# The second layer's experts: one unrolled stream of 64 tiles of 512 slots in place of four looped passes

### What does this kernel compute?

```python
cap = int(K * CAP_FACTOR * ((T + E - 1) // E))      # 1024; E, K, H = 8, 2, 512
scores = jax.nn.softmax(xt @ wg, axis=-1)
gates_k, idx_k = jax.lax.top_k(scores, K)
...
disp = disp.at[idx_k.reshape(-1), loc_c.reshape(-1)].add(contrib)
h = jax.nn.relu(jnp.einsum('ecd,edh->ech', disp, w1) + b1[:, None, :])
out = jnp.einsum('ech,ehd->ecd', h, w2) + b2[:, None, :]
gathered = out[idx_k, loc_c]
y = jnp.einsum('tk,tkd->td', gates_k * valid, gathered)
```

### What does the change do?

The weights of all 8 experts (4 MB) are loaded in the last block of the attention, and are split by ScalarE and VectorE, one expert at a time (128x1024), in the block in which GpSimd sends the last rows to their slots. The opening block, the four passes and the closing block become one block without a loop: all 8 slot loads are issued at its head, and 16 units of 512 slots, each of four hidden tiles of 128x512, run as one stream. A tile's down product is issued three tiles after its hidden product. GpSimd cuts the low part of one tile in four, between two pairs of a unit's four sends; the sends of a unit are issued two units later, the last two units' after the loop. The number of sends (64) stays.

```diff
+            b1 = sb("b1", [P, E1, HT], stack=own)
+            b2 = sb("b2", [P, E1], stack=own)
+            slot_junk = sb("slot_junk", [P, E1, ST], stack=own)
+            E_COLS = 2 * HID
+            own.enter_context(nc.sbuf_tensor("expert_place", [P, 2 * E1 * E_COLS], F32, side="right"))
+            E_HIGH_AT = MEMORY_END - 4 * E1 * E_COLS
+            E_AT = E_HIGH_AT - 4 * E1 * E_COLS
+            w_raw, w_low = [at(f"expert_{n}", [P, E1, 2, HID], dt, E_AT) for n, dt in (("raw", F32), ("low", F32R))]
+            w_high = at("expert_high", [P, E1, 2, HID], F32R, E_HIGH_AT)
+            expert_weights = ctx.enter_context(nc.semaphore("expert_weights"))
...
+                                for dst, n in ((b1, "b1"), (b2, "b2"), (slot_junk, "slot_junk")):
+                                    whole = t[n].rearrange("p (e n) -> p e n", n=ST) if n == "slot_junk" else t[n]
+                                    sp.dma_start(dst[:], whole).then_inc(expert_weights, 16)
+                                for e in range(E1):
+                                    sp.dma_start(w_raw[:, e, 0, :], t["w1"][e]).then_inc(expert_weights, 16)
+                                    sp.dma_start(w_raw[:, e, 1, :].rearrange("p (j d) -> p j d", d=P),
+                                                 t["w2"][e].rearrange("(j p) d -> p j d", p=P)).then_inc(expert_weights, 16)
...
+                        for e in range(E1):
+                            dve.wait_ge(S["t_w_high"], e + 1)
+                            minus_high(dve, w_low[:, e], w_raw[:, e], w_high[:, e]).then_inc(S["t_w_low"], 1)
...
+                        act.wait_ge(expert_weights, 16 * (3 + 2 * E1))
+                        for e in range(E1):
+                            act.activation(w_high[:, e], w_raw[:, e], ACT.Copy).then_inc(S["t_w_high"], 1)
...
-            def send_outputs(pool, i, to, tiles=range(ST)):
-                for n in tiles:
-                    pool.indirect_dma_start(outs_dram, bass.IndirectOffsetOnAxis(ap=to[i][:, n:n + 1], axis=0),
-                                            slot_out[i][:, n, :], None).then_inc(outs_sent, 16)
...
-                    @block.gpsimd
-                    def _(pool):
-                        pool.wait_ge(S["targets"], 2)
-                        if not first:
-                            pool.wait_ge(S["out_copied"], 1)
-                            send_outputs(pool, 1, targets, range(ST // 2))
-                        cut_hidden(pool, 0, 1)
-                        if not first:
-                            send_outputs(pool, 1, targets, range(ST // 2, ST))
-                        cut_hidden(pool, 1, 0)
-                        pool.wait_ge(S["out_copied"], 1 if first else 2)
-                        send_outputs(pool, 0, targets)
-                        pool.wait_ge(outs_sent, (e0 + 1) * (16 * ST))
-                S.end()
...
-            assert HT == 4 and E1 >= 4 and ST * P == 2 * BANK
-            expert_pass(0, True, False)
-            with nc.Fori(1, E1 // 2 - 1) as e2:
-                expert_pass(e2 * 2, False, False)
-            expert_pass(E1 - 2, False, True)
...
+            UNIT_TILES = BANK // P
+            HALF_UNITS = E1 * (ROOM // BANK)
+            HID_TILES = HALF_UNITS * HT
+            LAG, HID_RING, PART_RING, SENT_RING = 3, 3, 4, 3
+            Y0, SLOTS_BANK, OUT_BANK = 4, 6, 7
+            assert HT == 4 and ROOM == 2 * BANK
+            slots_raw = [sb(f"slots_raw{e}", [P, ST, ROW], stack=own) for e in range(E1)]
+            slotsT = [[sb(f"slotsT{i}{h}", [P, BANK], F32R, stack=own) for h in range(2)] for i in range(2)]
+            hid = [sb(f"hid{i}", [P, BANK], stack=own) for i in range(HID_RING)]
+            hid_parts = [[sb(f"hid_parts{i}{h}", [P, BANK], F32R, stack=own) for h in range(2)] for i in range(PART_RING)]
+            outT = [sb(f"outT{i}", [P, BANK], stack=own) for i in range(2)]
+            slot_out = [sb(f"slot_out{i}", [P, UNIT_TILES, P], stack=own) for i in range(SENT_RING)]
+            nobody = sb("nobody", [P, E1, ST], stack=own)
+            targets = sb("targets", [P, E1, ST], U32, stack=own)
...
+            def low_done(i):
+                u, j = divmod(i, HT)
+                if j == BY_POOL:
+                    return S["e_low_pool"], u + 1
+                return S["e_low_dve"], (HT - 1) * u + j + (0 if j > BY_POOL else 1)
+            def low_part(eng, i):
+                eng.wait_ge(S["e_high"], i + 1)
+                high, low = hid_parts[i % PART_RING]
+                minus_high(eng, low[:], hid[i % HID_RING][:], high[:]).then_inc(low_done(i)[0], 1)
...
+                    for e in range(E1):
+                        sp.dma_start(slots_raw[e][:], slots_dram[e * ROOM:(e + 1) * ROOM].rearrange("(n p) d -> p n d", p=P)) \
+                            .then_inc(S[f"e_in{e}"], 16)
...
+                    def turn_slots(u):
+                        e, c = divmod(u, 2)
+                        if c == 0:
+                            pe.wait_ge(S[f"e_in{e}"], 16)
+                        if u:
+                            pe.wait_ge(S["e_slots_low"], u)
+                        for n in range(UNIT_TILES):
+                            last = pe.transpose(ps[:, SLOTS_BANK, n * P:(n + 1) * P], slots_raw[e][:, c * UNIT_TILES + n, 0:P], ident[:])
+                        last.then_inc(S["e_turned"], 1)
+                    def hidden(i):
+                        u, j = divmod(i, HT)
+                        if j == 0:
+                            pe.wait_ge(S["e_slots_low"], u + 1)
+                        if i >= Y0:
+                            pe.wait_ge(S["e_hid"], i - Y0 + 1)
+                        product(pe, tile_bank(i), [w[:, u // 2, 0, j * P:(j + 1) * P] for w in (w_high, w_low)],
+                                [x[:] for x in slotsT[u % 2]]).then_inc(S["e_hid_ps"], 1)
+                    def down(i):
+                        u, j = divmod(i, HT)
+                        pe.wait_ge(*low_done(i))
+                        if j == 0 and u >= 2:
+                            pe.wait_ge(S["e_outT"], u - 1)
+                        product(pe, y_bank(u), [w[:, u // 2, 1, j * P:(j + 1) * P] for w in (w_high, w_low)],
+                                [x[:] for x in hid_parts[i % PART_RING]], start=(j == 0), stop=(j == HT - 1)).then_inc(S["e_down"], 1)
+                    def turn_out(u):
+                        pe.wait_ge(S["e_outT"], u + 1)
+                        if u:
+                            pe.wait_ge(S["e_out_copied"], u)
+                        for n in range(UNIT_TILES):
+                            last = pe.transpose(ps[:, OUT_BANK, n * P:(n + 1) * P], outT[u % 2][:, n * P:(n + 1) * P], ident[:])
+                        last.then_inc(S["e_out_turned"], 1)
+                    turn_slots(0)
+                    for i in range(HID_TILES + LAG):
+                        u, j = divmod(i, HT)
+                        if i < HID_TILES:
+                            hidden(i)
+                        if i >= LAG:
+                            down(i - LAG)
+                        if j == 1 and u + 1 < HALF_UNITS:
+                            turn_slots(u + 1)
+                        if j == 0 and u >= 2:
+                            turn_out(u - 2)
+                    turn_out(HALF_UNITS - 1)
...
+                    def slots_high(u):
+                        act.wait_ge(S["e_turned"], u + 1)
+                        if u >= 2:
+                            act.wait_ge(S["e_hid_ps"], HT * (u - 1))
+                        act.activation(slotsT[u % 2][0][:], ps[:, SLOTS_BANK, :], ACT.Copy).then_inc(S["e_slots_high"], 1)
+                    def high_part(i):
+                        act.wait_ge(S["e_hid"], i + 1)
+                        if i >= PART_RING:
+                            act.wait_ge(S["e_down"], i - PART_RING + 1)
+                        act.activation(hid_parts[i % PART_RING][0][:], hid[i % HID_RING][:], ACT.Copy).then_inc(S["e_high"], 1)
+                    def copy_out(u):
+                        act.wait_ge(S["e_down"], HT * (u + 1))
+                        if u >= 2:
+                            act.wait_ge(S["e_out_turned"], u - 1)
+                        act.activation(outT[u % 2][:], y_bank(u), ACT.Identity, bias=b2[:, u // 2:u // 2 + 1]).then_inc(S["e_outT"], 1)
+                    def copy_turned(u):
+                        act.wait_ge(S["e_out_turned"], u + 1)
+                        if u >= SENT_RING:
+                            act.wait_ge(S[f"e_sent{u % SENT_RING}"], 16 * UNIT_TILES * (u // SENT_RING))
+                        act.activation(slot_out[u % SENT_RING][:].rearrange("p n d -> p (n d)"), ps[:, OUT_BANK, :], ACT.Copy) \
+                            .then_inc(S["e_out_copied"], 1)
+                    slots_high(0)
+                    for i in range(HID_TILES + LAG):
+                        u, j = divmod(i, HT)
+                        if i < HID_TILES:
+                            high_part(i)
```

(131 more changed lines are left out.)

151 lines of the change are left out of this document (removed).

### What did one profiled run look like?

One profiled execution on the slowest core, in us unless ns is written; L12 is line 12 of the kernel. 1 busy time (PEld: TensorE's weight loads), 2 busy tenths in 40 slices (PEclk: granted clock), 3 DMA queues, 4 the chain that ended last, 5 costly groups with the idle time before them and its releaser, 6 DMA issues. The chain is left out here.

```text
span 1753.4 us, 21424 instructions
## 1 busy us (share of the span) xinstructions
PE 1359.1 (78%) x7398; PEld 766.3 (44%) x7398; DVE 1278.3 (73%) x2000; ACT 950.0 (54%) x1740; POOL 627.7 (36%) x636
## 2 busy tenths in 40 slices
PE   5798889888888888874799999999995561077760
PEld 4122222222222222211688988889984451055540
DVE  5888888888878888814888797796557985065554
ACT  3167877788878888784454655555541110043332
POOL 4431004200320023321355565566550115535553
PEclk8589999999999999996899999999997775588885
DMA  3111111121113110000000000000000001222215
GB/s 114 41 35 49 51 45 45 40 85 45 45 31 107 56 56 20 2 1 1 1 1 1 1 1 1 1 1 1 1 1 3 14 14 38 70 63 75 82 45 153
DMA packets 65708, 62.99 MB, mean 36 GB/s; under 512 B 8578, under 2 KB 57186, under 8 KB 65218
## 3 DMA queue, kind: packets, MB, share of 16 engines
q1 hardware_dynamic: 60177, 51.74, 10.3%
q0 software_dynamic: 4096, 8.92, 1.6%
q10 hardware_dynamic: 1329, 0.98, 0.2%
HBM read 35.01 MB, written 26.21 MB: 35 GB/s over the span
## 5 line engine op out<-in xcount | busy, mean ns | idle before, releaser
L381 DVE TENSOR_REDUCE row_max<-psum 128x1 f32<-128x1024 f32 x512 | 603.4, 1220 | 107.0 <-PE psum L374 95.6
L641 ACT ACTIVATE prob<-psum 128x512 f32<-128x512 f32 x1024 | 532.3, 609 | 146.1 <-PE psum L957 145.7
L374 PE MATMUL psum<-k_ops,q_ops 48*128 48x512 bf16 x1024 | 350.1, 404 | 12.1 <-DVE row_max L381 9.3
L957 PE MATMUL psum<-q_ops,k_ops 51*128 51x512 bf16 x1024 | 304.1, 386 | 49.0 <-ACT prob L641 33.2
L114 POOL TENSOR_TENSOR act_low<-acts,act_high 128x512 fp32r<-128x512 f32 (+1 forms) x200 | 260.8, 1304 | 222.2 <-ACT act_high L1232 222.0
L988 PE MATMUL psum<-prob,v_ops 128*32 128x512 f32 x2048 | 274.2, 607 | 24.3 <-ACT oT L605 23.3
L957 PEld LDWEIGHTS psum<-q_ops,k_ops 51*128 51x128 bf16 x1024 | 74.2, 94 | 372.4 <-ACT prob L641 270.6
L1226 ACT ACTIVATE gated<-psum 128x512 f32<-128x512 f32 (+1 forms) x200 | 119.6, 598 | 194.3 <-PE psum L110 193.1
L1398 DVE TENSOR_TENSOR prod<-gated,psum 128x512 f32<-128x512 f32 x176 | 120.8, 687 | 74.4 <-PE psum L110 50.5
L1232 ACT ACTIVATE act_high<-acts 128x512 fp32r<-128x512 f32 (+1 forms) x200 | 125.0, 625 | 32.9 <-DVE acts L1401 32.2
L1401 DVE TENSOR_TENSOR acts<-prod,psum 128x512 f32<-128x512 f32 x176 | 120.9, 687 | 6.0
(11 more groups left out here) (344 smaller groups left out, 2239.2 us busy)
## 6 DMA issues: line engine op xcount, KB each, us to landing
slots<-zeros SPq DMA_DIRECT2D x8, 576.0 KB, 5.0
slots_raw<-slots SPq DMA_DIRECT2D x8, 576.0 KB, 6.7
choice_outs<-zeros SPq DMA_DIRECT2D x8, 512.0 KB, 7.3
w_raw<-in_w_dram SPq DMA_DIRECT2D x16, 256.0 KB, 4.4
got<-choice_outs SPq DMA_DIRECT2D x8, 512.0 KB, 7.1
k_ops<-k_parts SPq DMA_DIRECT2D x31, 96.0 KB
q_ops<-q_parts SPq DMA_DIRECT2D x31, 96.0 KB
q_parts<-partq SPq DMA_DIRECT2D x18, 128.0 KB
```

The lines of the kernel that those rows point to most:

```text
L374: last = pe.matmul(wide_bank(m)[:, c, :], q_ops[u % BUFFERS][rows, p, n * P:(n + 1) * P], k_ops[u % BUFFERS][rows, p, c * BANK:(c + 1) * B ...
L381: dve.tensor_reduce(rows[:, column(i):column(i) + 1], wide_bank(m).rearrange("p a n -> p (a n)"), axis=AX, op=ALU.max).then_inc(S["a_freed ...
L641: act.activation(prob[k % PROBS][:, h, :], ps[:, score_bank(use), :], ACT.Exp).then_inc(S["a_exp"], 1)
L957: pe.matmul(ps[:, score_bank(use), :], k_ops[u % BUFFERS][rows, p, n * P:(n + 1) * P], q_ops[u % BUFFERS][rows, p, c * BANK:(c + 1) * BANK ...
```

### How long did it take before?

| what | us |
| --- | --- |
| median of 3 runs | 1754.95 (1754.37 to 1755.97) |
| the profiled execution's own time | 1755.15 |
| its span in the trace | 1753.4 |
| PE busy in the span | 1359.1 |
| DVE busy in the span | 1278.3 |
| ACT busy in the span | 950.0 |
| POOL busy in the span | 627.7 |

### Did it help?

Faster: a run takes 2.5% less time than it did.

The kernel takes 1712.02 us (median of 4, 1710.07 to 1714.93) against 1755.46 us before (median of 4 of the same comparison): ratio 0.9753, 95% interval 0.9735 to 0.9771, 43.4 us less. The profiled execution took 1710.07 us, its span is 1708.1 us against 1753.4.

What follows compares the result with a forecast made beforehand. No engine bounded the old stretch; GpSimd would pace the new stream at 6.9 us a unit. Ending near 1661 instead of 1716.4 won 55 us; row-send and load losses left 46, giving 1709 us, between 1692 and 1728.

Steps and rivals of the forecast that it cites:

- The stage is bounded by no engine: Between last row send and last output send, 195 us: passes alternate products, splits, sends and barriers; in one stream engines overlap.
- The pace of the stream: In the experts' stream: GpSimd's four sends, about 5.5 us, with one cut of 1.3 us make 6.9 us a unit.
- 24 matmuls and 8 turns: TensorE's work in one unit of the stream: 5.5 us of matmuls plus 1.0 us of turns, 6.5 us.
- the way to end slower: GpSimd's cut behind two sends stalls TensorE, clock at half, unit over 10.5 us: about 1765 us; chance of slower 0.03.
- VectorE, 5.5 to 6 us a unit: VectorE's load in the stream: eight operations of 128x512 a unit, 5.5 to 6 us.
- The output sends would last 110 us: In the stream: 64 sends of 1.4 us with 14 cuts of 1.4 us, from near 1551 to near 1661 us.
- The stream would start near 1535.5 us: Start of the experts' stream: slots land as before, no weight work is left, so it starts near 1535.5 instead of 1539.7.
- The row sends would lose 6 us: In the row-sending block: eight splits of 1.2 us among the sends cost about 6 us.
- Issuing 4 MB of loads in the block before: In the block before the row sends: issuing the early weight loads costs some 3 us.
- What the sum left out: The sum for the whole kernel: 55 us won in the stream, less row-send and load losses, leaves 46 us: 1709 us.
- the 9 us forecast as losses: Beside the stream: about 6 us of slower row sends and some 3 us of issuing loads.

### Why was the prediction right, and where its steps missed?

**The main cause.** The change won 43 us mainly because the block ends between passes of experts went away, and with them the stretches in which TensorE stood still: from the first product to the last output send 176.7 us became 130.8 us. Before, TensorE idled 55.9 us of that, 28.4 us in four waits at block starts (up to 8.9 us each, while the outputs of the pass were still being sent) and 17.6 us waiting for VectorE's subtractions; after, it idled 20.4 us. Another 10.4 us came from its own busy time, with the mean granted clock of the stretch at 0.96 instead of 0.86: behind the block starts before, a matmul took 0.63 us at half the clock (granted 0.50 from 1580.0 to 1584.5 us) instead of 0.39. The stream keeps the whole gain wherever the splits stand: with the weights loaded early as in the change, but split inside the stream, the kernel took 1711.5 us against 1712.0. The other part alone, weights loaded early and split beside the row sends with the passes kept and written out, took 1739.6 us, 17 us less than before: in the passes those splits stood in front of work that TensorE waited for, and the waits for VectorE fell from 17.6 to 0.5 us. Its waits at block starts were all there, 34.8 us, and the stream won some 27 us over it. In the stream the splits cost 3.4 us and beside the row sends 3.5, so there it makes no difference where they stand. No run took the barriers alone away, or loaded the weights inside the stream; that the barriers are the main part is read from these waits.

**The stage is bounded by no engine, and the stream overlaps them.** Right. From 1560 to 1625 us of the changed kernel TensorE is busy 90%, VectorE 89% and GpSimd 74% of the time (58.7, 57.6 and 47.8 of 65 us), against 68%, 56% and 51% (120.8, 99.0 and 90.7 of 176.7 us) over the stretch before.

**The pace of the stream: "GpSimd paces it, at 6.9 us a unit of 512 slots".** This step missed, in size and in its reason. A unit took 7.48 us. I had added up GpSimd's four sends and one cut and taken the sum as the pace. With the same sends and the same cut, but the cut ahead of the sends in GpSimd's program, a unit took 6.48 us and the kernel 1697.3 us. So the amount fits into 6.48 us, which is TensorE's own time: 24 matmuls and 8 turns, estimated at 6.5 us ahead of the run, and no idle time at all in 65 us of steady stream. The lost microsecond a unit is a matter of order, with what the order does to VectorE (below). The tile's high part was there at 1606.96 us, but two sends stood ahead of its cut, the cut began at 1609.19 and ended at 1610.46, and TensorE went on at 1610.52. The risk of just this stall, a cut that waits behind two sends, had been named as the way to end slower, priced at over 10.5 us a unit with TensorE's clock at half. It cost one microsecond, with the granted clock at 1.00 all through the steady stream. That the units fell near the 6.9 us forecast all the same was luck of a kind: the pace was taken from GpSimd's sum, and GpSimd was idle for a quarter of the time.

**VectorE, 5.5 to 6 us a unit.** Right for its work alone, too low for the changed kernel. With GpSimd's cut ahead of the sends VectorE was busy 5.6 us a unit (11.19 in two), in the changed kernel 6.6 (13.28 in two), with the same operations. There some of them stood behind GpSimd's cut: the subtraction at 1609.53 us took 1.49 us instead of 0.68 and ended after the cut did. With all cuts on VectorE, a unit took 6.66 us and the kernel 1703.7 us, so VectorE still had room for one more cut, at 0.68 us against GpSimd's 1.27.

**The output sends would last 110 us from 1551 to 1661 us, and later by what the row sends lose.** They ran from 1554.0 to 1668.1 us, 114 us, with a slower unit than forecast.

**The stream would start near 1535.5 us, 14.2 us behind the last row send.** Right in direction, too small: the first product came 12.1 us behind it instead of 18.5, a gain of 6.4 us where 4.2 were forecast.

**The row sends would lose 6 us to the eight splits beside them.** Right mechanism, too large: 40 sends took 53.9 us instead of 50.4, and with the splits moved into the stream they took 50.4 again. Beside VectorE's eight subtractions a send took 1.97 us instead of 0.96, as the timeline of the changed kernel shows, but only three sends took that and a fourth 1.38:

```profile
1482.31 9.17 DVE L121 TENSOR_TENSOR expert_low<-expert_raw,expert_high 128x1024 fp32r<-128x1024 f32 x8
...
1484.68 1.97 POOL L1544 DMA_INDIRECT slots<-h_rows,to_slot  x1 [0.30 <-issue]
1486.95 1.97 POOL L1544 DMA_INDIRECT slots<-h_rows,to_slot  x1 [0.30 <-issue]
1489.22 1.97 POOL L1544 DMA_INDIRECT slots<-h_rows,to_slot  x1 [0.30 <-issue]
```

Such a send, with the 0.30 us behind it, lasted as long as two subtractions of 1.15 us: it lost 1.0 us for every two of them, not for each. The Trainium skill says in "SBUF — State Buffer", section "Who interferes with whom", that a VectorE instruction with two inputs in SBUF contends with a GpSimd instruction that reads SBUF, and that the order of issue decides which of the two is held up. For the subtractions the trace agrees: the one that began 0.34 us behind GpSimd's cut took 1.49 us instead of 0.68. For sends the same section infers that a subtraction of two tensors does not hold up the making of their descriptors; here a send beside such subtractions took 1.97 us instead of 0.96, and the measurement decides.

**Issuing 4 MB of loads in the block before would cost 3 us.** Wrong place: the loads are issued at 1330 to 1340 us, in the block of the attention's first batch. The first row send of the last routing block came 0.55 us later than before, and from 1471.1 to 1478.2 us in other kernels with the same loads, so no cost of theirs is shown.

**What the sum left out.** Leaving the stream's long block took 7.5 us from the last send to the next block's first load, where 2.9 us stood before: 4.6 us. With the last eight sends in a short block of their own the end was 2.9 us again, and GpSimd idled 5.7 us at the long block's end, 3.5 of them after the last instruction of any engine. With half the output sends left out, the long block's end took 4.9 us. Why is open.

The total came out at 1712.0 against 1709 forecast because misses cancelled, which was luck. Of the 9 us forecast as losses beside the stream, 4.0 came (3.5 and 0.55), and the start gained 2.1 us more than forecast. Against that, the first output send came 16.6 us behind the first product instead of 15.5, and the sends lasted 4 us longer. So the last send ended at 1668.1 us where the sum gives 1661 + 9 = 1670. Behind it, leaving the block cost 4.6 us that the sum did not have, and the last block was 1.6 us shorter.

### What carries over to other kernels?

Where one in-order engine has both urgent work (a cut that the next product waits for) and work that nobody waits for (sends), the urgent goes first in the program: here that order alone was worth a microsecond of 7.5 in every unit, with the same amount of work. An engine's summed work tells the pace only if nothing urgent stands behind something slow; ask of every item in its queue when it is ready, when it starts, who waits, and what runs beside it on another engine. And when a change has two parts, price each against the schedule that the other one leaves: splitting the weights ahead of the experts was worth 17 us to the passes, and to the stream nothing over splitting them inside it.

### What did the runs show of the hardware?

- A VectorE operation on 8 elements of 128 partitions took 1.61 us instead of 0.17 when it began at 1600.89 us, just ahead of a GpSimd subtraction of 1601.17 to 1602.47 us. The eight of its kind took 1.44 us in the mean there, and 0.16 both with every cut on VectorE and with GpSimd's cut ahead of its sends.
- The same 128x512 subtraction takes 0.68 us on VectorE and 1.27 to 1.31 us on GpSimd.
- From the last send to the next block's first load it was 7.5 us behind the unrolled block with all 64 output sends, in the changed kernel and in three variants (the cuts on VectorE, the splits in the stream, the cut first); 4.9 us behind the same block with 32 sends; and 2.9 us behind a block of eight sends, in the kernel before and with the last eight sends in a block of their own.
